# Layer 1 and layer 2 products of a CIN kernel in bursts of two and four groups, with one layer 2 group in four shared with GpSimd

## The edit

One step now takes two layer 1 groups and then four layer 2 groups, on all engines. Within a layer 1 group TensorE does all products with high parts first, then those with low parts. There are six buffers for high parts in place of four, and layer 2 has two accumulators. GpSimd makes the fourth tile of every fourth layer 2 group (and of the last eleven, as before), and VectorE makes that of the others. Six groups in place of four go to TensorE unsplit at the start. There, the first products are made tile by tile, alternating between two groups; TensorE makes the second group's coarse block by a shift from rows already loaded, in place of a load; and the loads of the weights are queued between those of x, on one queue. The diff is cut to its core.

```diff
-HIGHS = 4
+HIGHS = 6
...
+WHOLE = 6
+FIRST_K = 4
+def burst2(k):
+    return [g for g in range(4 * k - LAG, 4 * k - LAG + 4) if 0 <= g < NG]
+def part2(k, j):
+    return [g for g in burst2(k) if (g + LAG) % 4 == j]
+def vector_order():
+    for q in range(WHOLE):
+        yield 1, q
+    yield 2, 0
+    yield 1, WHOLE
+    yield 2, 1
+    yield 1, WHOLE + 1
+    for j in range(3):
+        for g in part2(FIRST_K - 1, j):
+            yield 2, g
+    for k in range(FIRST_K, LAST_K + 2):
+        if 2 * k < NQ:
+            yield 1, 2 * k
+            yield 1, 2 * k + 1
+        for g in part2(k - 1, 3):
+            yield 2, g
+        for j in range(3):
+            for g in part2(k, j):
+                yield 2, g
+ORDER = {product: s for s, product in enumerate(vector_order())}
...
-    return g % 2 == 1 or g > first_g(NQ - 1)
+    return g % 4 == 1 or g > 2 * NQ - LAG - 2
...
         z1 = ctx.enter_context(nc.psum_tensor("z1", [P, 2, HALF], fp32))
-        z2 = ctx.enter_context(nc.psum_tensor("z2", [P, HALF], fp32))
-        z_out = ctx.enter_context(nc.psum_tensor("z_out", [P, 2, P], fp32))
+        z2 = ctx.enter_context(nc.psum_tensor("z2", [P, 2, HALF], fp32))
...
+            load_coarse(0)
+            load_first(0)
+            load_w1(0)
+            load_first(1)
+            load_first(2)
+            load_first(3)
+            load_w1(1)
+            load_w1(2)
             load_coarse(2)
+            load_w1(3)
+            load_coarse(3)
...
+            for k in range(FIRST_K - 1, LAST_K + 2):
+                for a in range(NA + 1):
+                    if a == 2:
+                        for g in part2(k - 1, 3):
+                            help2(g)
+                    if a < NA and 2 * k < NQ:
+                        rest(2 * k, a)
+                if 2 * k < NQ:
                     for a in range(NA):
-                        rest(q, a)
-                for g in groups_of(q):
-                    help2(g)
+                        rest(2 * k + 1, a)
+                for j in range(3):
+                    for g in part2(k, j):
+                        help2(g)
...
+            for a in range(NA):
+                dve.wait_ge(first_fine[a], 32)
+                if a == 0:
+                    dve.wait_ge(copied, 1)
+                tile1(0, a)
+                if a == 0:
+                    dve.wait_ge(shifted, 1)
+                if a == NA - 1:
+                    sum_weights(1)
+                tile1(1, a)
+                if a == 0:
+                    sum_weights(0)
+            dve.wait_ge(copied, copies(seq1(2)))
+            for a in range(NA):
+                tile1(2, a)
+                if a == 0:
+                    sum_weights(2)
+            sum_weights(3)
+            group1(3)
+            for q in range(L1G):
+                split_weights(q)
+            dve.wait_ge(fine_ready[1], fine_count(1))
+            dve.wait_ge(copied, copies(seq1(4)))
+            dve.wait_ge(tiles1_used, NA)
+            for a in range(NA):
+                tile1(4, a)
+            group1(5)
+            group2(0)
+            group1(6)
+            reduce1(0)
+            group2(1)
+            group1(7)
+            for j in range(3):
+                for g in part2(FIRST_K - 1, j):
                     group2(g)
-                if q == WHOLE + 1:
-                    early_rests(q)
-            reduce2(NCH - 1)
+            for k in range(FIRST_K, LAST_K + 2):
+                if 2 * k < NQ:
+                    group1(2 * k)
+                    group1(2 * k + 1)
+                for g in part2(k - 1, 3):
+                    group2(g)
+                for g in part2(k, 0):
+                    group2(g)
+                if k % 2 == 0 and k <= 2 * NCH:
+                    reduce1(k // 2 - 1)
+                for g in part2(k, 1):
+                    group2(g)
+                if k % 2 == 1 and k >= 5:
+                    reduce2((k - 5) // 2)
+                for g in part2(k, 2):
+                    group2(g)
...
+            def shift_rows():
+                pe.wait_ge(shift_made, 1)
+                pe.wait_ge(first_fine[0], 32)
+                for h in range(2):
+                    mm = nc.tensor.matmul(coarse_ps[:, 1, h * HALF:(h + 1) * HALF], shift16,
+                                          x_fine[0:F, 0, 0, h * HALF:(h + 1) * HALF], start=True, stop=True)
+                mm.then_inc(shifted, 1)
...
             def group1(q):
                 k = q % L1G
-                if q < WHOLE + L1G:
-                    pe.wait_ge(w1_lo_made, k + 1)
+                if q == WHOLE:
+                    pe.wait_ge(w1_lo_made, L1G)
                 for a in range(NA):
-                    t = q * NA + a
-                    if a >= pool_rests(q):
-                        pe.wait_ge(early_lo_made, early_before(q) + a - pool_rests(q) + 1)
-                    else:
-                        pe.wait_ge(lo_made, lows(q, a))
-                    high, low = high1[:, t % HIGHS], low1[:, q % PAIRS1, a]
+                    t = (q - WHOLE) * NA + a
+                    pe.wait_ge(hi_made, t + 1)
                     for h in range(2):
-                        for w, p in ((w1_hi, high), (w1_lo, high), (w1_hi, low)):
-                            mm = nc.tensor.matmul(z1[:, h, :], w[:, k * NA + a, :], p[:, h * HALF:(h + 1) * HALF],
-                                                  start=False, stop=(k == L1G - 1 and a == NA - 1 and p is low))
+                        for w in (w1_hi, w1_lo):
+                            mm = nc.tensor.matmul(z1[:, h, :], w[:, k * NA + a, :],
+                                                  high1[:, t % HIGHS, h * HALF:(h + 1) * HALF],
+                                                  start=False, stop=False)
+                    mm.then_inc(highs_used, 1)
+                for a in range(NA):
+                    t = (q - WHOLE) * NA + a
+                    pe.wait_ge(lo_made, t + 1)
+                    for h in range(2):
+                        mm = nc.tensor.matmul(z1[:, h, :], w1_hi[:, k * NA + a, :],
+                                              low1[:, q % PAIRS1, a, h * HALF:(h + 1) * HALF],
+                                              start=False, stop=(k == L1G - 1 and a == NA - 1))
                     mm.then_inc(tiles1_used, 1)
...
+            shift_rows()
             pe.wait_ge(small_loaded, 16)
-            for q in range(LAST_Q + 1):
-                if q < NQ:
-                    if q % L1G == 0:
-                        squares1(q // L1G)
-                    if q < WHOLE:
-                        whole1(q)
-                    else:
-                        group1(q)
-                if q == 5:
+            pe.wait_ge(ident_made, 1)
+            for k in range(LAST_K + 1):
+                if 2 * k < NQ:
+                    if k % 2 == 0:
+                        squares1(k // 2)
+                    for q in range(2 * k, 2 * k + 2):
+                        if q < WHOLE:
+                            whole1(q)
+                        else:
+                            group1(q)
+                if k % (2 * GRP) == 3 and k > 3:
+                    turn(k // (2 * GRP) - 1)
+                if k == 2:
                     pe.wait_ge(w2_loaded, 16)
-                    pe.wait_ge(ident_made, 1)
-                for g in groups_of(q):
+                for g in burst2(k):
                     group2(g)
-                if q % (L1G * GRP) == 10 and q > 10:
-                    turn((q - 10) // (L1G * GRP) - 1)
             turn(NCH // GRP - 1)
...
+            for k in range(FIRST_K, LAST_K + 2):
+                u, v = 2 * k, 2 * k + 1
+                if k % (2 * GRP) == 5 and k > 5:
+                    copy_out(k // (2 * GRP) - 1)
+                if u < NQ:
+                    round_high(u, 0)
+                for g in part2(k - 1, 3):
+                    copy2(g)
+                if u < NQ:
+                    round_high(u, 1)
+                if k % 2 == 0 and u < NQ:
+                    square(k // 2)
+                if u < NQ:
+                    round_high(u, 2)
+                if u < NQ:
+                    round_high(u, 3)
+                for g in part2(k, 0):
+                    copy2(g)
+                if k % 2 == 0 and u <= NQ:
+                    read_direct(k // 2 - 1)
+                if k % 2 == 0 and u <= NQ:
+                    read_hidden(k // 2 - 1)
+                if k % 2 == 1 and k >= 5:
+                    read_z2((k - 5) // 2)
+                if u < NQ:
+                    round_high(v, 0)
+                for g in part2(k, 1):
+                    copy2(g)
+                if u < NQ:
+                    round_high(v, 1)
+                for g in part2(k, 2):
+                    copy2(g)
+                if u < NQ:
+                    round_high(v, 2)
+                copy1(u + 2)
+                if u < NQ:
+                    round_high(v, 3)
+                copy1(v + 2)
```

(190 more changed lines are left out.)

121 lines of the change are left out of this document (37 added, 84 removed).

## What the kernel has to compute

```python
def _cin_layer(x0, hidden, W, b, n_fields, h_prev):
    Wr = W.reshape(W.shape[0], n_fields, h_prev)
    z = jnp.einsum('ofh,bef,beh->boe', Wr, x0, hidden) + b[:, None]
    return jax.nn.relu(z)
x0 = jnp.transpose(x, (0, 2, 1))            # x: 1024 x 64 x 32
z1 = _cin_layer(x0, x0, W1, b1, F, F)       # W1: 128 x 4096
direct1, nxt = (z1[:, :H1, :], z1[:, H1:, :])
hidden1 = jnp.transpose(nxt, (0, 2, 1))
z2 = _cin_layer(x0, hidden1, W2, b2, F, H1) # W2: 64 x 4096
out = jnp.concatenate([direct1, z2], axis=1)
return jnp.sum(out, axis=-1)
```

## Where the time went without the edit

| | us |
|---|---|
| time, median of 3 runs | 1706.01 (1705.49 to 1706.9) |
| the profiled execution's own time | 1705.72 |
| its span, first to last instruction | 1703.9 |
| TensorE matmul busy | 1670.7 (98%) |
| VectorE busy | 1588.8 (93%) |
| GpSimd busy | 1479.6 (87%) |
| ScalarE busy | 1048.9 (62%) |

### Profiler output for the unedited kernel

One profiled execution on the slowest core, in us unless ns is written; L12 is line 12 of the kernel. 1 busy time (PEld: TensorE's weight loads), 2 busy tenths in 40 slices (PEclk: granted clock), 3 DMA queues, 4 the chain that ended last, 5 costly groups with the idle time before them and its releaser, 6 DMA issues.

```text
span 1703.9 us, 19520 instructions
## 1 busy us (share of the span) xinstructions
PE 1670.7 (98%) x7272; PEld 856.5 (50%) x7272; DVE 1588.8 (93%) x464; ACT 1048.9 (62%) x1113; POOL 1479.6 (87%) x631
## 2 busy tenths in 40 slices
PE   6799999999999999999999999999999999999998
PEld 2455455555555555555555555555455455545552
DVE  5899999999999999999999999999999999999987
ACT  2566656666666666566666566666666665666652
POOL 0499899899999989998998989899999899989994
PEclk9999999999999999999999999999999999999999
DMA  9755576665676655666555766566766567666523
GB/s 226 182 136 138 143 176 154 155 145 140 148 186 148 148 142 142 165 168 154 141 140 143 182 152 160 136 145 153 180 148 145 135 147 175 159 152 146 137 66 87
DMA packets 77824, 256.71 MB, mean 151 GB/s; under 512 B 14496, under 2 KB 15648, under 8 KB 77600
## 3 DMA queue, kind: packets, MB, share of 16 engines
q1 hardware_dynamic: 76864, 252.24, 61.6%
q10 hardware_dynamic: 864, 3.21, 0.7%
HBM read 137.43 MB, written 0.52 MB: 81 GB/s over the span
## 4 chain that ended last, share of the span: by engine, by line
PE 93%; DVE 2%; DMA 1%; issue 1%; ACT 1%; POOL 1%; SPq 1%; ACTq 0%; DVEq 0%
PE z L447 51%; PE z L434 39%; PE z L404 2%; PE z L417 1%; DVE pairs L357 1%; DVE pairs L345 1%; DMA x_coarse<-xT 1%; POOL low L287 1%; ACT high L528 0%; DVE low L374 0%; DMA x_fine<-xT 0%; SPq L250 0%; ACT relus L547 0%; POOL pairs L298 0%; ACT h_base L539 0%
## 5 line engine op out<-in xcount | busy, mean ns | idle before, releaser
L287 POOL TENSOR_TENSOR low<-pairs,high 128x1024 fp32r<-128x1024 f32 x492 | 1166.8, 2394 | 198.6 <-ACT high L528 198.0
L357 DVE TENSOR_TENSOR pairs<-x_fine,coarse_ps 128x3072 f32<-128x3072 f32 (+1 forms) x256 | 988.1, 3862 | 60.7 <-PE z L447 58.3
L447 PE MATMUL z<-pairs,w 128*64 128x512 f32 x4096 | 906.3, 595 | 0.8 <-ACT relus L555 0.8
L528 ACT ACTIVATE high<-pairs 128x1024 fp32r<-128x1024 f32 x496 | 510.5, 1048 | 326.0 <-DVE pairs L345 322.8
L345 DVE TENSOR_TENSOR pairs<-x_fine,coarse_ps 128x4096 f32<-128x4096 f32 x127 | 561.1, 4418 | 18.7 <-ACT coarse_ps L508 13.3
L447 PEld LDWEIGHTS z<-pairs,w 128*64 128x64 f32 x4096 | 283.1, 137 | 559.0 <-issue 553.5
L434 PE MATMUL z<-high,w_hi 128*128 128x512 f32 x992 | 401.6, 405 | 7.1 <-POOL low L287 5.0
L434 PE MATMUL z<-high,w_lo 128*128 128x512 f32 x992 | 388.2, 391 | 0.0
L434 PE MATMUL z<-low,w_hi 128*128 128x512 f32 x992 | 386.5, 390 | 0.0
L298 POOL TENSOR_TENSOR pairs<-x_fine,h_coarse 128x1024 f32<-128x1024 f32 x125 | 301.5, 2412 | 2.1 <-PE z L447 2.1
L434 PEld LDWEIGHTS z<-high,w_hi 128*128 128x128 f32 x992 | 186.5, 188 | 141.2 <-issue 98.2
(11 more groups left out here) (23 smaller groups left out, 119.2 us busy)
## 6 DMA issues: line engine op xcount, KB each, us to landing
h_coarse<-h_base SPq DMA_DIRECT2D x434, 256.0 KB, 3.7
x_coarse<-xT SPq DMA_DIRECT2D x256, 256.0 KB, 4.8
x_fine<-xT SPq DMA_DIRECT2D x128, 256.0 KB, 4.5
x_fine<-xT SPq DMA_DIRECT2D x64, 512.0 KB, 7.0
pairs<-h_base SPq DMA_DIRECT2D x14, 256.0 KB, 5.1
pairs<-w1t ACTq DMA_DIRECT2D x4, 512.0 KB, 10.0
w<-w2t ACTq DMA_DIRECT2D x1, 1024.0 KB, 5.1
y<-y_sb SPq DMA_DIRECT2D x8, 64.0 KB
```

What stands on the lines that cost most here:

```text
L287: nc.gpsimd.tensor_tensor(low1[:, q % PAIRS1, a], pairs1[:, q % PAIRS1, a], high1[:, t % HIGHS].bitcast(fp32), ALU.subtract).then_inc(lo_m ...
L357: nc.vector.tensor_tensor(pairs2[:, g % PAIRS2, 0:n], x_fine[:, c % FINE, 0:n], spread(s, n), ALU.mult).then_inc(pairs_made, 1)
L447: mm = nc.tensor.matmul(z2[F * h:F * h + F, :], w2[:, NA * b + a, :], pairs2[:, g % PAIRS2, a, h * HALF:(h + 1) * HALF], start=(b == 0 and ...
L528: nc.scalar.activation(high1[:, t % HIGHS], pairs1[:, q % PAIRS1, a], ACT.Copy).then_inc(hi_made, 1)
```

## Timing with the edit

Change in run time: -1.7%.

The changed kernel takes 1676.24 us (1676.14 to 1676.77) against 1705.87 us, medians of four runs each: the ratio is 0.9826, with a 95% interval of 0.9809 to 0.9843.

The account below looks back on a forecast made before the run. It took VectorE to become as tight as TensorE in the steady stretch, limiting the gain there to 3 us, with 14 us more at the start: 1706 - 3 - 14 = 1689 us, range 1677 to 1707 us.

Parts of the forecast that it names:

- What bounds the middle: Steady stretch: TensorE never idle, VectorE idle 0.59 us a step, 0.06 after the change, so as tight as TensorE.
- the middle term: Steady stretch: a gain of 3 us, with VectorE letting only 7 us through and waits returning about 4.
- the remaining 0.06: VectorE, each steady step: idle time left after the change, letting 0.06 x 124 = 7 us through.
- waits for copied blocks: VectorE: waits for copied coarse blocks, 13.3 us over the run before, may return about 4 of them.
- The 0.53 us: VectorE, step of old size: added work, 2 x 0.25 x 1.058 us, as fewer layer 2 groups are short.
- TensorE's saving: TensorE over the run: longer bursts halve switches between layer 2 and split products, saving 6 to 12 us.
- The start: Start of the run: six unsplit groups and an earlier first product gain 14 us, the loosest term.
- The way to the slower side: VectorE without slack waits 0.2 us more a step, adding 25 us: 1714 us; chance of slower by over 0.2%: 0.16.

Follow-up runs that it names:

- the run with the lighter load: Changed kernel, but VectorE makes only the first three tiles of every layer 2 group, a fourth not made by GpSimd being left out: 1666.22 us, ratio 0.9767.

## Review

### Why the prediction had the direction and missed the size

It forecast 1689 us, 17 us faster, and 29.6 us were measured; the spans of the two profiles differ by 28.9, of which 12.9 lie ahead of chunk 2, 14.6 in the 29 chunks of the middle and 1.4 behind them. The main cause of the gain is what TensorE does: in bursts it needs 49.98 us for the products of a chunk in place of 50.72 (measured with TensorE alone and constant operands), and at the start it works with fewer and shorter gaps. VectorE's larger share of the tiles, since GpSimd now makes the fourth tile of one layer 2 group in four, takes about 10 us of this back: with GpSimd at every second group again the kernel took 1666.3 us against 1676.2.

**What bounds the middle: right.** The prediction said that VectorE becomes as tight as TensorE and then lets TensorE gain only so much. That is what happened: after the change VectorE is idle for 5.4 us of 1488, a chunk takes 51.31 us, and with VectorE's load made lighter it takes 51.06, which is TensorE's own work. The matmuls hide this, since TensorE shows next to no idle time in either kernel. It is seen at the products with low parts, which take 248.1 us in the changed kernel and 241.3 with VectorE's load lighter: about once in a chunk TensorE waits there for a low part. VectorE makes the product, ScalarE rounds it and GpSimd subtracts, so a late VectorE is felt at the end of this chain; with more work for GpSimd and less for VectorE the wait is gone. The Trainium skill, page "Trainium Kernel Development and Optimization", section Performance Expectations, calls matmul busy time a bad measure of how close a kernel is to its limit, because matmuls are pipelined. This trace agrees: TensorE shows 500.00 busy of 500 us at 51.82, 51.31 and 51.06 us a chunk.

**The step that failed: how much idle time VectorE has left, and with it the middle term.** The prediction put VectorE's idle time at 0.59 us a step (one layer 1 and two layer 2 groups), took off 0.53 for the longer instructions, and let the remaining 0.06, or 7 us over 124 steps, through as gain; waits for copied blocks were to take 4 of them, which left 3 us. The middle gained 14.6. In its 116 steps VectorE had 69.6 us idle and gave 49.7 to new work: 0.17 us a step were left, 20.0 us in all, of which waits took 5.4. That these make 14.6 is no check, since busy and idle time of VectorE make up the stretch; that VectorE bounds it is shown by the run with the lighter load. Two neighbours on VectorE in the trace before show where the 0.53 went wrong:

```profile
808.06 4.42 DVE L345 TENSOR_TENSOR pairs<-x_fine,coarse_ps 128x4096 f32<-128x4096 f32 x1
812.39 4.41 DVE L357 TENSOR_TENSOR pairs<-x_fine,coarse_ps 128x4096 f32<-128x4096 f32 x1
```

- The 0.53 us came from mean lengths, 61.5 us over 116 steps, and VectorE's busy time grew by 0.43 a step, from 1433.04 to 1482.70 us. Behind one full instruction the next starts after 4.33 us (812.39 - 808.06), though it lasts 4.42. That overlap of 0.09 us is lost wherever a wait or a gap stands between. In the 29 chunks 239 of the instructions began before the one ahead had ended, and after the change 376; by the starts and ends in the traces these overlaps add up to 19.7 and 31.4 us. Their difference is nearly all of the 11.8 us by which the mean lengths overstate the new work.
- The waits for copied blocks, put at 4 us, are the 5.4 us of waits that VectorE has left: about right.
- TensorE's saving was put at 6 to 12 us; 0.74 us over 31 chunks is 23 us. The prediction counted a late second matmul after a switch from layer 2 to split products, of 0.09 us; four steps save 0.74 us for four switches fewer, those in either direction counted, so a switch costs 0.18 us. A saving of 12 us would have held the middle below the 14.6 that it gained.

**The start: right in size, partly wrong in reason.** It said 14 us and measured 12.9, up to chunk 2. The 14 were twice the 6.2 us for which TensorE was idle from 45 to 60 us, so that the size is in part luck. A first product that comes earlier was no part of it, as the first product comes 0.4 us later. From the first product to the second chunk's first products it took 39.8 us before and 29.6 after: two waits, of 4.32 and 3.78 us, are gone, and the clock did not fall. The prediction did not name the second of them, which is a reuse of the accumulator and 3.78 of those 6.2 us; the other 2.43 are a wait for a low part, which two more unsplit groups can spare. With the first chunk back in the accumulator that all other chunks use, the 3.78 us returned and the kernel took 1680.7 us, 4.4 more.

**The way to the slower side: it did not come.** VectorE was to wait 0.2 us more in each step; after the change it waits 0.05 us a step in all. The division alone, put into the kernel before, made VectorE's waits for TensorE fall from 58.3 to 19.6 us and cost 1.7 us in all: idle time of an engine that stands behind another is there to be used. In the burst order the same division is dear, because TensorE needs less there.

What stays open is how the rest of the start's gain, beside 3.8 us of the accumulator and 1.8 us of the weights' queue, is shared among the products made tile by tile, the shift in place of a load, the order of the other loads and the two more unsplit groups: none of these was tried alone. Nor were the six buffers for high parts and the two accumulators of layer 2; with VectorE lighter the changed kernel reaches TensorE's own 51.06 us a chunk, so nothing else holds the middle back. In the last part, which is 1.4 us shorter, a wait of TensorE for ScalarE of 0.8 us is gone.

### What to carry to other kernels

When two engines come within half a per cent of each other, take the pace of the second from the distance between starts of instructions that follow one another directly, not from mean lengths, and test which one paces by making one of them lighter. Where a change has several parts, ask of each which engine it helps: here the bursts helped TensorE, and the division loaded the engine that was next. When the matmuls show no idle time, look for waits at the weight loads, and hold them against a run in which the other engine is lighter: here most of the waits put down to other engines after the change (37.7 us from 300 to 1500 us, against 3.9 before) were as long there, and only those for low parts, 8.3 us, were delays.

### What the runs showed of the hardware

- A change on TensorE between split products (fp32r, 128 columns of weights) and fp32 products with 64 columns of weights costs about 0.18 us, the mean of both directions: 0.74 us per four steps for four changes fewer, the same in both orders of the split products.
- VectorE's instructions overlap at their ends: 4.33 us from start to start at a length of 4.42. The Trainium skill, page "VectorE: DVE Perf Modes", section "The DRAIN you can't avoid", says that the next operation does not start until the pipeline has emptied, and that one that is not held starts earlier. In these records the next one starts 0.09 us before the one ahead of it ends, which agrees with the second; for the pace the measured distance between starts decides.
- GpSimd, at 461 of 500 us busy and with the fourth tile of every second layer 2 group, delayed no low part: from 300 to 1500 us no weight load waited for one, and the matmuls with low parts took 241.3 us, as with less work on GpSimd and a lighter VectorE.
- Gaps in TensorE's work at the start came with a lower granted clock behind them: 0.89 from 45 to 60 us with the 3.78 us wait, which ends at 46.33 us, put back, and 1.00 without it.
